# Attention stage: a computed spread of the projection work, and PSUM as three score banks and three 512-column maximum banks

## What was changed

Scores go round three banks of 512 columns where there were two. Maximum tiles are made as two halves of 512 columns that go round three banks, where two whole tiles had two banks each; VectorE reduces each half into its own column, and one small reduction at the step's end joins the halves and negates. The fill's places are computed: units carry an estimated load (scores, maximum tiles, products, sums), and the lowest level is sought at which all fill fits; a unit's fill is then split, half between its two scores and half behind the second. The maximum tiles that come two to a unit are put in odd units. Projections go by halves (query, key, query, key) and wait for half of x alone; the norm's small operations and `z_high` move to other units.

```diff
+    BANKS = 3
+    def max_tiles(e):
+        odd = [u for u in range(M_FIRST, M_FIRST + M_UNITS) if u % 2]
+        twice = MAXES - M_UNITS
+        double = {odd[i * len(odd) // twice] for i in range(twice)}
+        counts = [0 if not M_FIRST <= u < M_FIRST + M_UNITS else 2 if u in double else 1 for u in range(UNITS)]
+        return range(sum(counts[:e]), sum(counts[:e + 1]))
     def fill_plan(b, g):
...
+        tiles = []
         if g == 0:
-            add("v", 6, 2, 2)
-            add("v", 7, 4, 1)
-            for t in range(4):
-                add("q", t, 5 + 2 * t, 2)
+            tiles = [("v", 6, 2), ("v", 7, 2)] + [("q", t, 2) for t in range(4)]
             if not is_first(b):
-                for t in range(TILES):
-                    add("o", t, (13, 15, 18, 20, 22, 24, 26, 27)[t], (2, 1, 2, 2, 2, 2, 1, 2)[t])
+                tiles += [("o", t, 2) for t in range(TILES)]
         if g == 1:
-            for t in range(4):
-                add("q", t, (2, 7, 12, 18)[t], (5, 5, 4, 6)[t])
+            tiles = [("q", t, 2) for t in range(4)]
         if g == 2 and not is_last(b):
-            for t in range(2 * KT):
-                add("t", t, 1 + 2 * t, 1)
-            for t in range(4):
-                add("q", t, 18 + 2 * t, 2)
+            tiles = [("t", 0, 1), ("t", 1, 3), ("t", 2, 5), ("t", 3, 7), ("q", 0, 9), ("t", 4, 11), ("q", 1, 13),
+                     ("t", 5, 17), ("t", 6, 19), ("t", 7, 21), ("q", 2, 23), ("q", 3, 24)]
         if g == 3 and not is_last(b):
-            for t in range(4):
-                add("q", t, (2, 5, 8, 12)[t], (3, 3, 4, 4)[t])
-            for t in range(6):
-                add("v", t, 21 + 2 * t, 1 if t == 5 else 2)
+            tiles = [("q", t, 2) for t in range(4)] + [("v", t, 19 + 2 * t) for t in range(6)]
         if g == 3 and is_last(b):
-            for t in range(TT):
-                add("o", t, 24 + 2 * t, 2)
-        return plan
-    def max_tiles(e):
-        bounds = [MAXES * min(max(u - M_FIRST, 0), M_UNITS) // M_UNITS for u in (e, e + 1)]
-        return range(*bounds)
+            tiles = [("o", t, 23) for t in range(TT)]
+        steps_next = not (is_last(b) and g == GROUPS - 1)
+        load = [2.0] * UNITS
+        for e in range(UNITS):
+            load[e] += 1.1 * BLOCK * 4 if e % (2 * BLOCK) == 0 else 0.0
+            load[e] += 2.0 * len(max_tiles(e)) if steps_next else 0.0
+        load[0] += 12.0
+        load[HALF_UNITS] += 12.0
+        ends = {"q": 26}
+        limits = {HALF_UNITS - 1, R_UNIT - 1, UNITS - 1}
+        whole = {"t": TT, "q": PRODUCTS, "v": PRODUCTS, "o": PRODUCTS}
+        def place(level):
+            plan = {e: [] for e in range(UNITS)}
+            queue = [list(t) + [0] for t in tiles]
+            spare = 0.0
+            for e in range(UNITS):
+                limit = min(u for u in limits if u >= e)
+                spare = min(spare, 3.0) + (max(level - load[e], 0.0) if e > 1 or g == 2 else 0.0)
+                while queue and e % HALF_UNITS != 0:
+                    kind, t, first, done = queue[0]
+                    if e < first:
+                        break
+                    rest = whole[kind] - done
+                    to_come = sum(max(level - load[u], 0.0) for u in range(e + 1, limit + 1))
+                    if done == 0 and spare + to_come < 0.6 * rest:
+                        break
+                    now = rest if kind == "t" or e == limit else min(rest, int(spare + 0.5))
+                    if now <= 0:
+                        break
+                    plan[e].append((kind, t, done, done + now))
+                    spare -= now
+                    queue[0][3] += now
+                    if queue[0][3] == whole[kind]:
+                        queue.pop(0)
+                    break
+            ok = not queue and all(e <= ends.get(kind, UNITS) for e in plan for kind, _, _, _ in plan[e])
+            return plan, ok
+        for tenth in range(40, 400):
+            plan, ok = place(tenth / 10)
+            if ok:
+                break
+        slots = {}
+        for e in range(UNITS):
+            total = sum(end - begin for _, _, begin, end in plan[e])
+            early = total if e % (2 * BLOCK) == 0 else total - total // 2
+            before, behind = [], []
+            for kind, t, begin, end in plan[e]:
+                cut = end if kind == "t" else min(end, begin + max(early, 0))
+                if begin < cut:
+                    before.append((kind, t, begin, cut, cut == whole[kind]))
+                if cut < end:
+                    behind.append((kind, t, cut, end, end == whole[kind]))
+                early -= end - begin
+            slots[e] = (before, behind)
+        return slots
+    def z_unit(b, g):
+        if g > 0 or is_first(b):
+            return HALF_UNITS + 3
+        plan = fill_plan(b, g)
+        return 1 + max(e for e in range(UNITS) for kind, t, _, _, _ in plan[e][0] + plan[e][1]
+                       if kind == "o" and t < TT)
...
-        score_ps = psum("score_ps", [P, PAIR, CHUNK])
-        max_ps = psum("max_ps", [P, 2, HALVES, CHUNK])
+        score_ps = psum("score_ps", [P, BANKS, CHUNK])
+        max_ps = psum("max_ps", [P, BANKS, CHUNK])
...
             def row_maximum(n, t):
-                dve.wait_ge(m_ready, n * MAXES + t + 1)
-                if t == 0:
+                for kh in range(HALVES):
+                    tile = t * HALVES + kh
+                    dve.wait_ge(m_ready, n * MAXES * HALVES + tile + 1)
+                    if tile == 0:
+                        need(dve, maxed, n)
+                    nc.vector.tensor_reduce(half_max[:, t, kh:kh + 1], max_ps[:, tile % BANKS], AX.X, ALU.max
+                                            ).then_inc(half_maxed, 1)
+                if t == MAXES - 1:
+                    dve.wait_ge(half_maxed, (n + 1) * MAXES * HALVES)
                     need(dve, rows_turned, n)
-                nc.vector.tensor_reduce(row_max[:, t:t + 1], max_ps[:, t % 2], AX.XY, ALU.max, negate=True
-                                        ).then_inc(maxed, 1)
+                    nc.vector.tensor_reduce(row_max[:], half_max[:], AX.X, ALU.max, negate=True).then_inc(maxed, 1)
...
             def project(b, group, t, bank, begin, end):
-                pe.wait_ge(x_split, (b + 1) * 2 * KT)
+                which, half = t % 2, t // 2
+                pe.wait_ge(x_split, b * 2 * KT + (half + 1) * KT)
...
             def max_scores(b, g, n, t):
-                need(pe, maxed, n * MAXES + t - 1)
                 for kh in range(HALVES):
-                    last = nc.tensor.matmul(max_ps[:, t % 2, kh], queries[0:3 * HEAD, parity, j, qt * P:(qt + 1) * P],
-                                            keys[0:3 * HEAD, parity, j, kh * CHUNK:(kh + 1) * CHUNK],
-                                            start=True, stop=True)
-                last.then_inc(m_ready, 1)
+                    tile = t * HALVES + kh
+                    need(pe, half_maxed, n * MAXES * HALVES + max(tile - BANKS + 1, 0))
+                    nc.tensor.matmul(max_ps[:, tile % BANKS], queries[0:3 * HEAD, parity, j, qt * P:(qt + 1) * P],
+                                     keys[0:3 * HEAD, parity, j, kh * CHUNK:(kh + 1) * CHUNK],
+                                     start=True, stop=True).then_inc(m_ready, 1)
...
             def score(n, g, e, i):
-                need(pe, exp_made, n * SCORES + PAIR * e + i - 1)
-                nc.tensor.matmul(score_ps[:, i], keys[:, g % 2, j, kt * P:(kt + 1) * P],
+                at = PAIR * e + i
+                need(pe, exp_made, n * SCORES + max(at - BANKS + 1, 0))
+                nc.tensor.matmul(score_ps[:, at % BANKS], keys[:, g % 2, j, kt * P:(kt + 1) * P],
...
                         score(n, g, e, 0)
+                        taken = fill(b, g, n, plan[e][0], taken)
                         score(n, g, e, 1)
                         for t in tiles[1:]:
                             max_scores(b, g, n + 1, t)
+                        taken = fill(b, g, n, plan[e][1], taken)
```

More of the change, by code:

```diff
@@ L1236, in is_first @@
         return isinstance(b, int) and b == 0
-    def fill_plan(b, g):
[L1245 to L1250, removed]
+    def max_tiles(e):
[4 more added lines that the diff above has]
+        return range(sum(counts[:e]), sum(counts[:e + 1]))
@@ L1303, in attention_phase @@
         qk_lo = sbuf("qk_lo", [P, 2, SEQ], F16)
+        half_max = sbuf("half_max", [P, MAXES, HALVES])
         row_max = sbuf("row_max", [P, MAXES])
@@ L1339, in attention_phase @@
         stacked = ((sem("stacked00"), sem("stacked01")), (sem("stacked10"), sem("stacked11")))
-        m_ready, maxed = sem("m_ready"), sem("maxed")
+        m_ready, half_maxed, maxed = sem("m_ready"), sem("half_maxed"), sem("maxed")
         rows_turned, rows_made, rows_split, rows_stacked = (sem("rows_turned"), sem("rows_made"), sem("rows_split"),
@@ L1350, in attention_phase, with spare_bank @@
```

(66 more changed lines are left out.)

## What the kernel has to compute

```python
def _L1_attn_ref(x, Wq, bq, Bq, Aq, Wk, bk, Bk, Ak, Wv, bv, Bv, Av, Wo, bo, Bo, Ao):
    # 16 heads of 32; lora_linear(x, W, b, Bm, Am) = x @ W.T + b + 0.5 * (x @ Bm.T) @ Am.T
    q = _split(lora_linear(x, Wq, bq, Bq, Aq))
    k = _split(lora_linear(x, Wk, bk, Bk, Ak))
    v = _split(lora_linear(x, Wv, bv, Bv, Av))
    scores = jnp.einsum('bhqd,bhkd->bhqk', q, k) * SCALE
    attn = jax.nn.softmax(scores, axis=-1)
    out = jnp.einsum('bhqk,bhkd->bhqd', attn, v)
    out = out.transpose(0, 2, 1, 3).reshape(B, L, H * hd)
    return lora_linear(out, Wo, bo, Bo, Ao)
...
x = _layernorm(x + _L1_attn_ref(x, ...), axis=-1)
```

## Baseline

| | before |
|---|---|
| median of 3 runs | 3099.64 us (3095.62 to 3104.74) |
| the profiled execution | 3103.26 us |
| its span | 3101.5 us |
| TensorE (PE) busy | 2679.5 us, 86% |
| VectorE (DVE) busy | 1733.3 us, 56% |
| ScalarE (ACT) busy | 1166.4 us, 38% |
| GpSimd (POOL) busy | 950.9 us, 31% |

### Profiler output for the unedited kernel

How to read it: one execution, slowest core, us unless ns; L and a number is a source line. 1 busy time by engine, 2 the same in 40 slices (tenths; PEclk the granted TensorE clock), 3 DMA queues, 4 the chain that set the end, 5 groups by cost and what they waited for, 6 DMA issues and landing times. The chain is left out here.

```text
span 3101.5 us, 36360 instructions
## 1 busy us (share of the span) xinstructions
PE 2679.5 (86%) x13043; PEld 1266.2 (41%) x13043; DVE 1733.3 (56%) x2122; ACT 1166.4 (38%) x1857; POOL 950.9 (31%) x491
## 2 busy tenths in 40 slices
PE   7999910999999766888998889988898876999998
PEld 6888810555555432222232223322232212444443
DVE  3655568644348355666667665676667723334334
ACT  2221211222222120566555664556555662222221
POOL 0000034000000000566646665566646781000000
PEclk9999965999999867899999999999999998999999
DMA  3122123201002121121212121121211102000110
GB/s 122 45 78 65 44 98 111 85 28 55 27 27 84 44 83 51 44 73 35 72 42 72 45 79 32 42 86 29 71 42 57 60 1 110 28 28 28 42 40 28
DMA packets 88282, 172.91 MB, mean 56 GB/s; under 512 B 10944, under 2 KB 11072, under 8 KB 87744
## 3 DMA queue, kind: packets, MB, share of 16 engines
q1 hardware_dynamic: 84576, 166.10, 16.5%
q10 hardware_dynamic: 3552, 4.79, 0.5%
HBM read 107.57 MB, written 63.05 MB: 55 GB/s over the span
## 5 line engine op out<-in xcount | busy, mean ns | idle before, releaser
L1552 ACT ACTIVATE att_probs<-att_score_ps,att_exp_scale 128x512 f32<-128x512 f32 x1024 | 671.4, 687 | 536.6 <-PE att_score_ps L1824 521.1
L1664 DVE TENSOR_REDUCE att_row_max<-att_max_ps 128x1 f32<-128x1024 f32 x512 | 605.7, 1215 | 139.0 <-PE att_max_ps L1807 137.8
L1467 POOL TENSOR_TENSOR att_prob_sums<-att_prob_sums,att_probs 128x1024 f32<-128x1024 f32 x256 | 606.3, 2389 | 73.5 <-ACT att_probs L1552 72.5
L1824 PE MATMUL att_score_ps<-att_queries,att_keys 98*128 98x512 f16 x1024 | 373.5, 396 | 62.0 <-ACT att_probs L1552 50.0
L1807 PE MATMUL att_max_ps<-att_keys,att_queries 96*128 96x512 f16 x1024 | 317.7, 393 | 91.0 <-DVE att_row_max L1664 79.2
L836 POOL TENSOR_TENSOR ffn_var_eps<-ffn_moments,ffn_eps 128x4 f32<-128x4 f32 x16 | 3.2, 200 | 1009.9 <-DVE ffn_moments L940 1009.9
L1463 POOL TENSOR_TENSOR att_prob_sums<-att_probs 128x1024 f32<-128x1024 f32 x64 | 153.8, 2414 | 509.7 <-ACT att_probs L1552 509.6
L1838 PE MATMUL att_mix_ps<-att_probs,att_v 128*32 128x512 f32 x2048 | 286.1, 632 | 1.9 <-ACT att_probs L1552 0.8
L1824 PEld LDWEIGHTS att_score_ps<-att_queries,att_keys 98*128 98x128 f16 x1024 | 97.9, 98 | 422.9 <-ACT att_probs L1552 313.1
L869 ACT ACTIVATE ffn_gated<-ffn_gate_ps,gate_scale 128x512 f32<-128x512 f32 x96 | 66.2, 690 | 380.6 <-PE ffn_up_ps L1024 377.6
L973 DVE TENSOR_TENSOR ffn_hidden<-ffn_up_ps,ffn_gated 128x512 f32<-128x512 f32 x88 | 60.8, 690 | 260.8 <-ACT ffn_gated L869 260.8
(11 more groups left out here) (214 smaller groups left out, 4886.0 us busy)
## 6 DMA issues: line engine op xcount, KB each, us to landing
ffn_x_tok<-after_stage SPq DMA_DIRECT2D x16, 1024.0 KB, 7.6
att_x_tok<-after_stage SPq DMA_DIRECT2D x16, 1024.0 KB, 9.1
att_queries<-att_query_rows SPq DMA_DIRECT2D x32, 384.0 KB, 4.8
att_keys<-att_key_rows SPq DMA_DIRECT2D x32, 384.0 KB, 6.0
ternary_raw<-in_L_ffn_w SPq DMA_DIRECT2D x3, 2816.0 KB, 18.2
ret_x_t<-in_L_attn_x_T SPq DMA_DIRECT2D x8, 1024.0 KB, 7.3
ret_x_tok<-in_L_attn_x SPq DMA_DIRECT2D x8, 1024.0 KB, 5.4
after_stage<-ret_total SPq DMA_DIRECT2D x8, 1024.0 KB, 5.0
```

The costliest lines, as they stand in the source:

```text
L1467: nc.gpsimd.tensor_tensor(sums, sums, probs[:, kt % RING, heads], ALU.add).then_inc(pooled, 1)
L1552: nc.scalar.activation(probs[:, kt % RING, PAIR * pair + i], score_ps[:, i], ACT.Exp, scale=exp_scale[:, 0:1]).then_inc(exp_made, 1)
L1664: nc.vector.tensor_reduce(row_max[:, t:t + 1], max_ps[:, t % 2], AX.XY, ALU.max, negate=True).then_inc(maxed, 1)
L1824: nc.tensor.matmul(score_ps[:, i], keys[:, g % 2, j, kt * P:(kt + 1) * P], queries[:, g % 2, j, half * CHUNK:(half + 1) * CHUNK], start=Tr ...
```

## Expected

TensorE's fixed order bounds the attention stage, its idle time being added to the end, with VectorE becoming the second limit. Terms -38 - 20 + 5 + 5 = -48 us gave 3050 us, range 2990 to 3100.

## On the chip

Slower: a run takes 1.1% more time than it did.

The kernel became slower by 1.1%: 3136.12 us median (3132.22 to 3139.62, 4 runs) against 3101.57 us beside it, a ratio of 1.0111 (95% interval 1.0091 to 1.0130). The profiled execution's span is 3130.4 us, 28.9 us above that of before.

The account below looks back on a forecast made before the run.

Parts of the forecast that it names:

- maximum waits, net -20 us: TensorE's 63.7 us of waits for VectorE's reduction: spreading helps, less slack and split reductions cost; net -20 us taken.
- score waits, -38 us: TensorE's 58.4 us of waits for Exp emptying score banks: even fill and a third bank remove about two thirds, -38 us.
- VectorE becomes the second limit by 84 us of added work: Attention stage: two half reductions cost 165 ns more a tile, 84 us over 512 tiles, making VectorE the second limit.
- "+5 us" for projections that follow each other closely through one bank: Attention stage: fill tiles now closely follow each other through the single fill bank, adding 5 us to 15.0 of waits.
- for the prologue: Prologue: VectorE sets the pace of 32 tiles, each 165 ns longer, +5 us.
- The strongest case against the forecast: Attention: VectorE pauses stop TensorE, maximum waits double to 127 us, about 3135 us; slower by over 0.3% given 0.16.

## Review

### Why the prediction was wrong

**The main cause.** The ring of PSUM banks for maximum tiles went from two tiles to one and a half, and with three halves TensorE runs into VectorE's pauses and stands. In the changed kernel with two score banks, three maximum banks in place of four cost 64 us (3152.8 against 3088.3 us) and raised TensorE's waits before maximum products from 73.3 to 120.4 us, with nearly the same busy time of VectorE. PSUM changed alone on the old plan took 3144.9 us; the spread alone took 3091.0, the whole change 3136.1, the kernel before 3102.

**What the ring can't take.** A large part are pauses for the projections' low parts (the float32 projection minus its float16 rounding, a subtraction on VectorE). Of the waits before maximum products, 6.0 of 91.0 us lay within low parts before the change and 37.4 of 123.9 after it; with PSUM changed alone it was 21.4 of 131.8, so they are not the only pauses. In the changed kernel, of 64 low parts the 26 that overlapped no GpSimd instruction took 692 ns in the mean, the 38 that did took 2087 ns, up to 6495 ns, and each of the 38 ended 0.55 us behind the end of a GpSimd instruction. The Trainium skill, "SBUF — State Buffer", section "SBUF: two separate sides", says that a VectorE operation with two SBUF inputs and a GpSimd operation that reads SBUF hold one port pair in turn, each for its whole instruction; these durations and ends agree. Such pauses were there before (1474 ns a low part in the mean); the ring decides what they cost: with two score banks, three maximum banks in place of four took the waits within low parts from 19.5 to 38.8 us. With the low parts moved to GpSimd, 1157 ns each, the same three maximum banks gave 3080.6 us, 55 us less than the change and faster than the kernel before. This also took 83 us of work from VectorE; whether the length of the pauses or that work counts more was not tested apart.

**Step "maximum waits, net -20 us": failed, with the wrong sign.** It forecast shorter waits before maximum products, because it granted the even spread of the projection work more than the shorter ring costs. In the steps the waits rose from 63.7 to 96.8 us, over the whole attention from 91.0 to 123.9, +33 both times. The spread alone saved none (92.1 us with the old PSUM); with the new PSUM it saved 8 us (131.8 to 123.9). The ring's cost was left unsized, and it was 47 us of waiting: the sum compared average rates of VectorE, and no single pause against the time that the ring covers.

**Step "score waits, -38 us": nearly the size, another cause.** They were to fall by the spread and a third score bank together. They fell by 29 us in the steps (32 over the whole attention), but the spread alone did not lower them: they stayed at 62.9 us (62.0 before). The third bank did most of it: 62.2 us with two, 29.8 with three, other things equal; with three banks the spread took off another 9 us (39.0 with PSUM changed alone). In time the third bank is worth only some 0.5% of the kernel (ratios 1.0165 and 1.0111), 17 us, because part of the waiting moved: with it the product with the values waited 11.5 us in place of 0.9, and maximum products 123.9 in place of 120.4.

**Step "VectorE becomes the second limit by 84 us of added work": failed.** Two reductions of 681 ns cost 147 ns more a tile than one of 1215, 75 us in 512 tiles, and VectorE's busy time in reductions grew by 31.9 us only. With a ring of two tiles the kernel took as long with two reductions a tile as with one (3088.3 and 3091.0 us, both 0.9962 of before).

**Steps "+5 us" for projections that follow each other closely through one bank, and for the prologue.** The first had the wrong sign: projections' waits fell by 8.7 us, by the spread (6.0 us with it alone, 15.0 with PSUM changed alone). The second came true: from the first maximum product to the first turning of maxima the prologue took 66.6 us where it took 61.4, +5.2. No term stood for the product with the values, which lost 10.4 us in the steps, mostly to ScalarE's copy that empties its bank (6.0 us) and to Exp (5.1); it waited so only in kernels with three score banks (11.5 to 13.0 us, against 0.9 to 1.9 with two).

**What the sum left out: busy time.** It added up idle time alone. Of the span's 28.9 us, only 12.9 are TensorE's idle time; 16.0 are busy time with an unchanged number of matmuls. Most of this seems to be the clock. Summed over the traces, TensorE was busy at the lower of its two levels (1.2 GHz) for 174.2 us before and 204.9 after; eight products with the values that take 1.07 us at the higher level take 1.94 at the lower, and by this ratio the 30.7 us more cost about 14 us (an estimate). Long waits grew too: those of 1.5 us or more before maximum products, summed over the trace, rose from 42 to 84 us (11 and 14 of them one wait for key rows), and behind one of them, in which TensorE was busy for 0.46 of 2.5 us, the granted clock is 0.50 where it was 1.00. That the waits bring the clock down was not tested by a run of its own; the mean granted clock was 0.929 to 0.932 in all four executions of the changed kernel and 0.936 to 0.942 in those of the kernel before that ran beside the experiments. The clock is not the whole loss: PSUM changed alone lost more at 0.934 to 0.938, with 30.6 us more idle time.

The strongest case against the forecast had the right path: each of VectorE's pauses stops TensorE, about 3135 us. It had been given 0.16. That its figure came so near the measured 3136 us is in part luck: it added up 36 us of idle time, with maximum waits doubled to 127 us, where idle time grew by 12.9 us and busy time by 16.0.

### What to carry to other kernels

Size a PSUM ring by the consumer's longest pause, not by its mean rate (with four banks and with three VectorE was busy for 1754 and 1763 us, and the kernels were 64 us apart; the length of the pauses alone was not varied): find in the trace the longest instruction between two of its turns, waits included, and count how many tiles the producer makes in it. Banks taken from one ring for another must be priced on both; here a bank was worth 64 us in one ring and 17 in the other, where it took off 32 us of waits and part of them came back behind another bank. Where a ring can't grow, shorten the pause: moving a contended operation to the engine that holds it up was worth 55 us here.

### What the runs showed of the hardware

A VectorE subtraction of 128x512, a float32 and a float16 tile of SBUF, took 691 to 693 ns with GpSimd idle and 2087 ns in the mean beside GpSimd's instructions, mostly additions of 128x1024 (2379 ns each); all 38 subtractions beside GpSimd ended 546 to 553 ns behind the end of a GpSimd instruction, the longest (6495 ns) behind the third that it met. GpSimd made the same subtraction in 1157 ns (median). A reduction of 512 columns from PSUM took 681 ns, one of 1024 took 1215 ns. Eight products with the values took 1.07 us at a granted clock of 1.00 and 1.94 us at 0.50.
